# Decoder block with experts: expert rows scattered to the output block by block, expert units moved behind the last dense unit

### What does this kernel compute?

```python
x = x + L0_attn(layernorm(x))                 # linear attention, 16 heads
x = x + L0_xattn(layernorm(x), ctx, mask)     # cross attention to 77 keys
x = x + L0_ffn(layernorm(x))

def L0_ffn(x):
    x1 = x @ sw1 + sb1;  x2 = x @ sw2 + sb2
    sh = _ln(silu(x1) * x2, s_ln_g, s_ln_b)
    shared_out = sh @ sw3 + sb3
    x_moe = x[index_b, index_t]                                   # 512 rows
    shared_scores = sigmoid(x_moe @ sg_w.T + sg_b)
    expert_scores = sigmoid(x_moe @ eg_w.T + eg_b)
    top1_idx = argmax(expert_scores + exp_bias, axis=-1)
    weights = softmax([shared_scores, top1_score], axis=-1)       # shared_w, expert_w
    h1 = einsum('md,ehd->meh', x_moe, ew1) + eb1;  h2 = ... ew2 + eb2
    z = _ln(silu(h1) * h2, sel_ln_g, sel_ln_b)
    out_all = einsum('meh,edh->med', z, ew3) + eb3
    expert_out = out_all[m, top1_idx[m]]
    return shared_out.at[index_b, index_t].set(shared_out[index_b, index_t] * shared_w + expert_out * expert_w)
```

### What does the change do?

- The order of the units becomes F0 to F4, G, F5, F6, F7, M0, M1, M2.
- Expert bias `eb3` enters each block's last products as one more bf16 product (72 rows that hold the bias in three bf16 parts), as `eb1` and `eb2` did before. The transposes of the one-hot rows, the four products with `be_3` and VectorE's additions of them are gone.
- Ahead of the expert units GpSimd scatters, for each gathered token, a row of 258 values (weighted shared sum, expert weight, token number) into the expert's slot order. A fill of 1,408 such rows with zeros and a token number that lies outside the output is stored during the attention stage. Each expert unit loads its blocks of these rows.
- VectorE evicts each block as product times weight plus base; GpSimd scatters that block to the output at its token numbers. Rows with a number outside the output are not written. The stores of results, the gathers, the additions and the four scatters at the end are gone: 11 scatters to the output and 4 for the bases take their place.
- GpSimd's sums of `x` and `y_bias` for two units stand behind the variance chain of the step after the gathered unit; the table of the blocks' experts (`map_blocks`) is computed one step later.
- The last expert unit (3 blocks) has its transposes, evictions and last products in two parts, of two blocks and of one.

```diff
 UNITS = (tuple(("F", g) for g in range(5)) + (("G", 0),) + tuple(("F", g) for g in range(5, NG - 1))
-         + tuple(("M", k) for k in range(NMG)) + (("F", NG - 1),))
+         + (("F", NG - 1),) + tuple(("M", k) for k in range(NMG)))
...
+BW = D + 2
+BASE_AT = -(-(NT + NBLK) * P * D // BW)
+NOWHERE = 2 * NB * S
...
+        def part_bank(n, lo):
+            return 3 if lo else 0
...
+        def parts(n):
+            return ((0, 2), (2, size(n))) if n == NU - 1 else ((0, size(n)),)
...
+                if t == 2 * TPB:
+                    load(base_v, empty[:, :].unsqueeze(1).to_broadcast([P, NBLK, BW]), emptied)
...
-            def store_ys(k):
+            def load_base(k):
                 b = blocks_of(k)
-                sp.wait_ge(ys_ready, 2 * (k + 1))
-                sp.wait_ge(ys_copied, min(2 * (k + 1), NBLK - 2 * NMG))
-                sp.dma_start(ys_v[:, b.start:b.stop, :], ys[:, b.start:b.stop, :]).then_inc(ys_stored, 16)
+                sp.wait_ge(based, 16 * MT)
+                sp.dma_start(res[:, b.start:b.stop, :], base_v[:, b.start:b.stop, :]).then_inc(base_loaded[k], 16)
...
-                    for j in range(size(n)):
-                        mm = transpose(bank[0][:, j * P:(j + 1) * P], m_z[:, j, :])
-                    mm.then_inc(mztr_done, 1)
+                    for lo, hi in parts(n):
+                        for j in range(lo, hi):
+                            wait(pe, mzn_ready, GT * k + j + 1)
+                            mm = transpose(bank[part_bank(n, lo)][:, j * P:(j + 1) * P], m_z[:, j, :])
+                        mm.then_inc(mztr_done, 1)
...
-                    pe.matmul(bank[1 + j // 2][:, (j % 2) * D:(j % 2 + 1) * D], z_t[:, n % 2, j * P:(j + 1) * P],
-                              w, start=True, stop=True).then_inc(y_done, 1)
+                    dst = bank[1 + j // 2][:, (j % 2) * D:(j % 2 + 1) * D]
+                    mm = pe.matmul(dst, z_t[:, n % 2, j * P:(j + 1) * P], w, start=True, stop=is_dense(n))
+                    if is_moe(n):
+                        b = GT * UNITS[n][1] + j
+                        mm = pe.matmul(dst, block_hot[:, b:b + 1].to_broadcast([BIAS_ROWS, P]), be_16[:, 2 * HF:2 * HF + D],
+                                       start=False, stop=True)
+                    mm.then_inc(y_done, 1)
...
-                if q == GATHERED + 1:
-                    onehot_features(pe)
...
-                if q in (FIRST_M, FIRST_M + 1):
-                    gathered_bias(pe, q - FIRST_M)
...
+                if is_moe(n):
+                    k = UNITS[n][1]
+                    b = blocks_of(k)
+                    dve.wait_ge(base_loaded[k], 16)
+                    dve.tensor_copy(token_u[:, b.start:b.stop], res[:, b.start:b.stop, D + 1]).then_inc(token_ready, 1)
...
-                    elif j < 2:
-                        dve.tensor_copy(ys[:, GT * UNITS[n][1] + j, :], y).then_inc(ys_ready, 1)
+                    else:
+                        b = GT * UNITS[n][1] + j
+                        dve.scalar_tensor_tensor(out=res[:, b, 0:D], in0=y, scalar=res[:, b, D:D + 1], in1=res[:, b, 0:D],
+                                                 op0=ALU.mult, op1=ALU.add).then_inc(ys_ready, 1)
...
                 if q == GATHERED:
                     choose_slots()
+                if q == GATHERED + 1:
                     map_blocks()
-                if q == GATHERED + 1:
                     weigh()
                 if q == GATHERED + 2:
                     weights()
                     for m in range(MT):
                         add_shared(m)
-                if q in (FIRST_M, FIRST_M + 1):
-                    add_expert_bias(q - FIRST_M)
-            for m in range(MT):
-                add_expert(m)
...
+            def place_bases():
+                pool.wait_ge(emptied, 16)
+                pool.wait_ge(meta_ready, 2)
+                for m in range(MT):
+                    pool.wait_ge(ga_ready, m + 1)
+                    pool.indirect_dma_start(out=to_base, out_offset=bass.IndirectOffsetOnAxis(slot_y[:, m:m + 1], 0),
+                                            in_=g_a[:, m, :], in_offset=None).then_inc(based, 16)
+
+
+            def scatter_blocks(n):
+                if is_moe(n):
+                    k = UNITS[n][1]
+                    pool.wait_ge(token_ready, k + 1)
+                    pool.wait_ge(out_stored, 16 * (NG + 1))
+                    for b in blocks_of(k):
+                        pool.wait_ge(ys_ready, b + 1)
+                        pool.indirect_dma_start(out=A["out"], out_offset=bass.IndirectOffsetOnAxis(token_u[:, b:b + 1], 0),
+                                                in_=res[:, b, 0:D], in_offset=None, bounds_check=NB * S - 1,
+                                                oob_is_err=False).then_inc(scattered, 16)
+
+            for q in range(3, NU + 2):
+
+                scatter_blocks(q - 2)
...
-                    bias_tiles(q + 1)
+                elif q == GATHERED + 1:
+                    norm_h3(q + 2)
+                    invert_variance(q - 1)
+                    bias_tiles(q)
+                    bias_tiles(q + 1)
+                elif q == GATHERED + 2:
+                    invert_variance(q - 1)
+                    place_bases()
+                    bias_tiles(q + 1)
                 else:
-                    at(q)
-            pool.wait_ge(ys_stored, 16 * NMG)
-            for m in range(MT):
-                gather(m, g_ys, from_ys, slot_y, gathered_ys[m])
-            pool.wait_ge(out_stored, 16 * (NG + 1))
-            for m in range(MT):
-                pool.wait_ge(gout_ready, m + 1)
-                pool.indirect_dma_start(out=A["out"], out_offset=bass.IndirectOffsetOnAxis(idx_u[:, m:m + 1], 0),
-                                        in_=g_out[:, m, :], in_offset=None).then_inc(scattered, 16)
+                    invert_variance(q - 1)
+                    invert_blocks(q)
```

More of the change, by code:

```diff
@@ L102, in decoder_block @@
         we_3 = sb("we_3", [P, NE, D])
[L103 to L106, removed]
+        be = sb("be", [BIAS_ROWS, 2 * HF + D])
+        be_rest = sb("be_rest", [BIAS_ROWS, 2 * HF + D])
+        be_mid = sb("be_mid", [BIAS_ROWS, 2 * HF + D], BF16)
+        be_16 = sb("be_16", [BIAS_ROWS, 2 * HF + D], BF16)
         own_expert = sb("own_expert", [BIAS_ROWS, NE])
-        be_3 = sb("be_3", [NE, D])
         w_gate = sb("w_gate", [P, CH, NE + 1])
@@ L205, in decoder_block @@
         hs_in = wide_[:, 0:2816].rearrange("p (b d) -> p b d", b=NBLK)
[L206 to L211, removed]
+        res = wide_[:, 2816:2816 + NBLK * BW].rearrange("p (b d) -> p b d", b=NBLK)
+        g_x2, g_sh, hg = (wide_[:, n:n + 1024].rearrange("p (m d) -> p m d", m=MT) for n in (5632, 6656, 7680))
+        g_a = wide_[:, 8704:8704 + MT * BW].rearrange("p (m d) -> p m d", m=MT)
+        m_th, m_u, m_z = (wide_[:, n:n + 512].rearrange("p (j n) -> p j n", j=GT) for n in (9792, 10304, 10816))
+        empty = sb("empty", [P, BW])
+        token_u = sb("token_u", [P, NBLK], U32)
         ones16 = sb("ones16", [P, P], BF16)
@@ L293, in decoder_block @@
                                        "first", "zve", "zr", "x2_biased", "wide"))
[L295 to L298, removed]
+        logit_pe, rank_pe, mxa_done, mztr_done = (
+            sem(f"pe_g_{n}") for n in ("logit", "rank", "mxa", "mztr"))
+        elog_done, mth_ready, mzt_ready, pair_exp, hg_scaled = (
+            sem(f"act_g_{n}") for n in ("elog", "mth", "mzt", "pair", "hg"))
         (idx_ready, cols_ready, g_stat, g_agg, logit_ready, gate_chain, onehot_ready, pair_ready,
          rank_read, slot_ready, block_ready, mu_ready, mz_ready, mstat_done, mzmv_ready, mzn_ready, ys_ready, gsh_ready,
-         ga_ready, gb_ready, gout_ready) = (
+         ga_ready, meta_ready, token_ready) = (
             sem(f"dve_g_{n}") for n in ("idx", "cols", "stat", "agg", "logit", "gate", "onehot", "pair",
                                         "rank_read", "slot", "block", "mu", "mz", "mstat", "mzmv", "mzn", "ys", "gsh",
-                                        "ga", "gb", "out"))
+                                        "ga", "meta", "token"))
         h3_pooled, g_ve, g_nr, hg_ready, mve_ready, mr_ready = (
@@ L308, in decoder_block @@
         hs_loaded = [sem(f"hs_loaded{k}") for k in range(NMG)]
-        ys_stored = sem("ys_stored")
         gathered = sem("gathered")
-        gathered_ys = [sem(f"gathered_ys{m}") for m in range(MT)]
+        emptied, based = sem("emptied"), sem("based")
+        base_loaded = [sem(f"base_loaded{k}") for k in range(NMG)]
         scattered = sem("scattered")
@@ L322, in decoder_block @@
         hs_v = rows_2[NT * P:(NT + NBLK) * P, :].rearrange("(b p) d -> p b d", p=P)
-        ys_v = rows_2[(NT + NBLK) * P:(NT + 2 * NBLK) * P, :].rearrange("(b p) d -> p b d", p=P)
         to_hs = rows_2[0:(NT + NBLK) * P, :]
-        from_ys = rows_2[0:(NT + 2 * NBLK) * P, :]
+        n_base = NB * S * 2 * D // BW
```

(81 more changed lines are left out.)

3 lines of the change are left out of this document (removed).

### What does the profiler show before the change?

One profiled execution on the slowest core, in us unless ns is written; L12 is line 12 of the kernel. 1 busy time (PEld: TensorE's weight loads), 2 busy tenths in 40 slices (PEclk: granted clock), 3 DMA queues, 4 the chain that ended last, 5 costly groups with the idle time before them and its releaser, 6 DMA issues. The chain is left out here.

```text
span 405.0 us, 10541 instructions
## 1 busy us (share of the span) xinstructions
PE 373.2 (92%) x3490; PEld 267.1 (66%) x3490; DVE 299.5 (74%) x931; ACT 166.2 (41%) x401; POOL 268.3 (66%) x410
## 2 busy tenths in 40 slices
PE   8999899999999999999999999998799979989950
PEld 3575677777767777677777767777666647577630
DVE  2647768888888887988887887876555658998641
ACT  3262354353455346345345324424265443234410
POOL 5136767776677756776767666798888685823435
PEclk9999999999999999999999999999999989999995
DMA  7992790300300110130030021012000410352233
GB/s 241 336 265 56 205 297 18 77 15 15 65 30 15 36 48 15 26 68 16 15 66 27 14 43 40 16 42 51 28 28 13 146 64 0 124 187 94 75 100 125
DMA packets 36284, 31.83 MB, mean 79 GB/s; under 512 B 4059, under 2 KB 35432, under 8 KB 36232
## 3 DMA queue, kind: packets, MB, share of 16 engines
q1 hardware_dynamic: 33976, 27.20, 23.3%
q0 software_dynamic: 1120, 3.36, 2.9%
q10 hardware_dynamic: 1136, 0.60, 0.6%
HBM read 14.64 MB, written 12.32 MB: 67 GB/s over the span
## 5 line engine op out<-in xcount | busy, mean ns | idle before, releaser
L1532 POOL TENSOR_TENSOR s_t<-s_t,causal 128x512 f32<-128x512 f32 x64 | 80.1, 1273 | 21.1 <-ACT s_t L863 21.0
L473 PE MATMUL bank<-h1t,w_qkv 128*128 128x512 f32 x112 | 55.4, 617 | 0.9 <-DVE x L1107 0.8
L1143 DVE TENSOR_TENSOR s_t<-sbank,causal 128x512 f32<-128x512 f32 x64 | 40.8, 679 | 0.0
L1524 POOL TENSOR_TENSOR state_wide<-state,own_pair 128x256 f32<-128x256 f32 x28 | 17.1, 612 | 34.9 <-DVE state L1097 33.0
L480 PE MATMUL bank<-w_qkv,h1t 128*128 128x256 f32 x128 | 35.9, 403 | 2.2 <-DVE arena L1063 2.1
L863 ACT ACTIVATE s_t<-sbank 128x512 f32<-128x512 f32 x64 | 34.2, 587 | 9.1 <-PE sbank L494 9.0
L532 PE MATMUL bank<-s_t,vp 128*32 128x128 f32 x1024 | 34.8, 275 | 3.0 <-DVE s_t L1143 1.0
L494 PE MATMUL sbank<-arena 32*128 32x256 f32 x512 | 36.7, 400 | 0.0
L1107 DVE TENSOR_TENSOR x<-bank,x 128x256 f32<-128x256 f32 x32 | 13.6, 424 | 28.4 <-PE bank L611 28.3
L704 PE MATMUL sbank<-h1t,w 128*128 128x512 f32 x72 | 33.0, 596 | 0.5 <-ACT h1t L863 0.5
L611 PE MATMUL bank<-w_out,attn_t 128*128 128x256 f32 x128 | 33.3, 383 | 0.0
(11 more groups left out here) (217 smaller groups left out, 841.6 us busy)
## 6 DMA issues: line engine op xcount, KB each, us to landing
rden_t<-rden SPq DMA_DIRECT2D x64, 64.0 KB
rows<-x SPq DMA_DIRECT2D x32, 128.0 KB, 1.7
x<-in_x SPq DMA_DIRECT2D x7, 512.0 KB, 7.4
out<-x SPq DMA_DIRECT2D x7, 512.0 KB
we<-in_we SPq DMA_DIRECT2D x1, 2048.0 KB
rows<-zeros SPq DMA_DIRECT2D x1, 1408.0 KB, 7.4
xmask<-in_mask POOLq DMA_DIRECT2D x2, 616.0 KB, 6.6
we<-in_we SPq DMA_DIRECT2D x1, 1024.0 KB
```

What stands on the lines that cost most here:

```text
L473: mm = pe.matmul(dst[:, :], w_qkv[:, ch, cb * P:(cb + 1) * P], h1t[:, g % 3, ch, :], start=(ch == 0), stop=(ch == CH - 1))
L1143: dve.tensor_tensor(s_t[:, r, :, :], sbank[r][:, :].rearrange("p (s q) -> p s q", s=4), causal[:, :].unsqueeze(1).to_broadcast([P, 4, P]), ...
L1532: pool.tensor_tensor(s_t[:, r, :, :], s_t[:, r, :, :], causal[:, :].unsqueeze(1).to_broadcast([P, 4, P]), ALU.mult)\
```

### How long did it take before?

| | |
|---|---|
| time, median of 3 runs | 408.91 us (408.35 to 410.88) |
| profiled execution, its own time | 406.88 us |
| its span in the trace | 405.0 us |
| PE busy | 373.2 us (92%) |
| DVE busy | 299.5 us (74%) |
| POOL busy | 268.3 us (66%) |
| ACT busy | 166.2 us (41%) |
| PE busy from 359 to 391 us | 30.59 of 32.00 us |
| PE busy from 391 to 405 us | 0.21 of 14.00 us |

### What did the forecast say?

TensorE was taken to bound the layer up to 391 us, then a serial end. Seven scatters from near 387 us (9.0) plus 2.4 end the span near 398.4, 6.6 earlier; less half a microsecond, 402.8 us, range 399.8 to 406.8.

### What happened to the run time?

The edit saved 1.5% of the run time.

| | before | after |
|---|---|---|
| time, median | 409.02 us (4 runs, 408.35 to 410.88) | 402.93 us (4 runs, 402.47 to 403.8) |
| profiled execution, its own time | 406.88 us | 403.8 us |
| its span | 405.0 us | 402.0 us |
| last TensorE product ends | 391.2 us | 395.2 us |
| from there to the end of the span | 13.8 us | 6.8 us |

The ratio is 0.9846 (95% interval 0.981 to 0.9883): 6.1 us faster. The two traces differ by 3.0 us only, since the profiled execution of before lies 2.1 us under its median and that of after 0.9 us over its own. The experiments come back to that. Ratios leave out the one execution of a slower state (408.59 us, with the base scatters one step later); the medians keep it.

The account below looks back on a forecast made before the run.

Parts of the forecast that it names:

- the serial end: Behind TensorE's last products at 391 us: gathers from 391.92, last scatter 401.61, span end 405.0; gathers, additions and store wait go.
- M0's four hidden: At the end of the kernel: M0's four output scatters were expected to hide, leaving the last seven, 1.28 us apart.
- the expert products end 3 to 5 us earlier: End of TensorE's work: expert products end 3 to 5 us before the old last products; seven scatters start near 387 us.
- the lead: TensorE's 3 to 5 us gain: two bias product groups of 1.12 us, perhaps 1.25 us wait, against 1 to 1.5 us added.
- The drain: Last expert unit, no dense work covering it: inversion (0.86 us), products (1.56 us) and the transposes between them lie open.
- The bias table: Attention stage: wider bias splitting, given half a microsecond together with the 1.4 MB fill.
- the spread of the bias sums: TensorE near 357 us: may free the 1.25 us it waited for a row behind GpSimd's 4.66 us of bias sums.
- The strongest way to the other side: Sums still hold VectorE, base scatters delay evictions, expert units start 4 us later, drain eats the rest: 410 us; slower: 0.05.

### Why the time was predicted and its sum was not

**The main cause.** The change made the kernel 6.1 us faster (409.02 to 402.93 us) by two things of like size that add to more together than apart. The end behind TensorE's last product was rebuilt and fell from 13.8 to 6.8 us, while that product came 4.0 us later; with the new end but GpSimd's bias sums (and the table of the blocks' experts) put back, the kernel took 407.17 us, 2.0 us less than the 409.13 of before beside it. And the sums were moved behind the variance inversion: moved alone in the kernel before they gave 2.2 us (407.01 against 409.25 us), and in the new order 4.2 us, because with them in the old place TensorE waited 4.01 us and then ran 3.75 us of products that take 1.97. The bias `eb3` as a product and the last unit in two parts were not tested by themselves.

**Step: the serial end is what the change removes, and order and block scatter do it together. Right for the end.** From TensorE's last product to the end of the span it was 13.8 us before, 15.7 with the order of the units alone, 21.5 with the block scatter but the old order, and 6.8 with both. The order alone keeps the store, gathers and additions behind a drain; the old order puts eleven scatters behind the last dense store. Their times, 414.95 and 417.51 us, are both above the 409 of before, but the first also holds the wait of 3.98 us that the sums make in the new order.

**Step: scatters 1.28 us apart, M0's four hidden, 2.4 us behind the last. Right.** The changed kernel's last scatters start 1.28 us apart, 2.4 us follow the last one, and 11.3 us pass from the first of the seven to the end, 11.4 by the forecast. M0's four were hidden.

**Step: the expert products end 3 to 5 us earlier than the last products did, so that the last seven scatters start near 387 us. Wrong.** The last product ended at 395.2 us, 4.0 us later than the 391.2 of before, and the seven scatters started at 390.74 us. The forecast span of 398.4 us was 402.0 in the trace, 400.1 in a second one. The terms named for the lead do not give it: two groups of bias products (1.12 us each) and 1.25 us of wait, less 1 to 1.5 us of new products, are 2.0 to 2.5 us. And three things went the other way:
- The drain. The three waits of TensorE around the last units' transposes and products (1.40, 1.55 and 0.77 us) were foreseen only as work lying open, with no price in the sum. They are 3.7 us.
- The bias table. It was given half a microsecond with the fill. The splitting of the doubled table costs 1.07 us of VectorE (0.40, 0.27 and 0.40 us), and TensorE's tiles came 1.1 us later behind the three places. The fill shows no shift of its own.
- GpSimd's queue ahead of the expert units: VectorE's eviction of F6 stood 4.5 us behind the base scatters and a bias sum, and TensorE waited 0.91 us behind it. With the base scatters one step later the kernel took 403.81 us, no gain: the eviction came only 1.2 us earlier, and the base rows still landed near 382 us, behind F7's store on the queue that issues them. What this delay costs stays open.

**Step: the spread of the bias sums may free 1.25 us. Much too small.** It gave 2.2 us in the old order of the units and 4.2 us in the new one. The new order puts F7's normalization between the sums, and so makes the wait that the new place of the sums removes; the prediction priced it by a row of the old order. The strongest way to the other side was that the sums hold VectorE as long as before. In the changed kernel they did so for little (a VectorE operation of 0.68 us took 1.22), but the mechanism is real: with the sums in their old place in the new order, a VectorE operation of 0.18 us took 5.14 us while they ran. The Trainium skill, "SBUF — State Buffer", section "SBUF: two separate sides", says that VectorE with two inputs in SBUF and GpSimd contend for one pair of ports that goes to one of them for a whole instruction; that trace agrees that VectorE is held, with 0.18 against 5.14 us. In it VectorE was free at 355.85 us and then waited for GpSimd's inversion, which ended at 357.24: GpSimd's own order, not the held VectorE, released TensorE last.

**A term that the prediction did not have: TensorE's clock.** The two profiled executions, one of each kernel, explain 3.0 us of the 6.1. In single stretches of an execution the granted clock falls to 0.50, the lower of its two levels, each time behind a wait of TensorE: products of 1.97 us took 3.45 to 3.75 us behind waits near 357 us. By what such products took longer, a stretch costs an estimated 1.3 to 2.6 us. All four traces of the kernel before (406.9 to 407.7 us) have at least one such stretch, the slowest of them two; the two traces of the changed kernel have one (403.8 us) and none (401.93 us). That the usual execution of before, 409 us, has one or two more is likely but was not shown: over 32 executions the mean granted clock was 0.984 in the four fastest (407.0 to 407.3 us), 0.975 to 0.977 in those of 410 to 411 us and 0.971 in the slowest of 412.6 us, but the traces stop at 407.7 us. The changed kernel's four times show no such order (402.47 us at 0.985, 403.8 at 0.993). With the sums in their old place both kernels of the new order have the slow stretch, from 359 us on, behind a wait of 4 us, in the one trace of each. The Trainium skill, "TensorE: Matmul & The Clock Gate", section "What's actually happening", says that the array runs at half its clock unless it has been busy; 1.97 against 3.75 us behind the wait agrees.

It is luck, then, that the forecast of 402.8 us met 402.93 so closely: two errors went against each other. Most of the 6.1 us was expected from the end, which gave 2.0 us with the sums in their old place and the wait that they make there, and at most 1.25 us from the sums, which gave 2.2 us alone and 4.2 us on top of the new end.

### What carries over to other kernels?

Price a reordering by the queue that it makes, not by the rows of the old order: a step that is harmless between two sums of another engine can put 4 us in front of TensorE when the units are swapped. A serial end goes away only when the work in it is moved and the thing that it waits for is moved ahead as well; run each part alone and the whole without it before giving either the credit. And compare more than one trace when the times of one kernel spread by more than the difference sought.

### What did the runs show of the hardware that was not expected?

- A VectorE operation with two inputs in SBUF can be held through several GpSimd instructions in a row: 4.06 us behind two sums of 2.33 us each in the kernel before, 5.14 us behind sum, normalization and sum in the changed kernel with the sums put back. With the order of the units alone it got in after the first of the same three (1.78 us). The operation in the kernel before, then in the changed one, where no sum runs beside it:

```profile
349.81 4.06 DVE L1398 TENSOR_TENSOR oh_score<-onehot,score 128x32 f32<-128x32 f32 x1
```

```profile
353.23 0.18 DVE L1398 TENSOR_TENSOR oh_score<-onehot,score 128x32 f32<-128x32 f32 x1
```

- Output scatters whose unused rows are dropped (512 of 1,408 rows are used) cost GpSimd as much as full ones: 1.28 us apart in both kernels.
- The same program ran the same products at either clock. Behind the waits near 355 and 357 us they took 1.97 us in three traces of the kernel before (waits of 1.04 to 1.48 and 0.83 to 1.25 us) and 3.45 us in one (2.15 and 0.37 us).
